# First layer's attention of a two-layer transformer: two phases of two quads per batch, rings of three banks, values matmuls ahead of the second-pass bank

### Which function is being tuned?

```python
def _L0_xattn_ref(key, value, query, mask, Wk, bk, Wq, bq, Wv, bv, Wp, bp):
    N, S, E, H = (2, 256, 128, 16)
    D = E // H
    ...
    q = _heads(query, Wq, bq)
    k = _heads(key, Wk, bk)
    v = _heads(value, Wv, bv)
    scale = 1.0 / jnp.sqrt(jnp.float32(D))
    scores = jnp.einsum('bhsd,bhtd->bhst', q, k) * scale
    scores = jnp.where(mask == 0, jnp.float32(-1000000000000.0), scores)
    probs = jax.nn.softmax(scores, axis=-1)
    ctx = jnp.einsum('bhst,bhtd->bhsd', probs, v)
    ctx = ctx.transpose(0, 2, 1, 3).reshape(query.shape[0], -1, E)
    return ctx @ Wp.T + bp
...
def reference(x, ctx_1024, mask_SxS2_ik0, ...):
    x = x + _L0_xattn_ref(ctx_1024, ctx_1024, _layernorm(x, axis=-1), mask_SxS2_ik0, ...)
    x = x + _L0_ffn_ref(_layernorm(x, axis=-1), ...)
    x = x + _L1_xattn_ref(ctx_1024, _layernorm(x, axis=-1), mask_BxS2_bk0, ...)
    x = x + _L1_ffn_ref(_layernorm(x, axis=-1), ...)
    return x
```

### What does the change do?

A batch is now two phases of two quads. A phase has 16 half steps; in each TensorE writes one score tile (ring of three banks instead of two), multiplies the values of two heads, and then makes the second pass for two heads in one bank (ring of three single banks instead of two double ones). ScalarE weighs two heads at a time, the maxima are raised once per phase and turned and moved two heads at a time. The second pass lags the first by two quads. The keys of the next batch are projected and split early in the batch, but `q_st` and `k_st` are loaded after the first phase; the first three scores of the next batch are written in the last three half steps of this one.

```diff
-STEPS0 = KT + 1
-PER0 = QUADS * STEPS0
-LATER = ((2, 3, 4), (5, 6), (7,), ())
+PAIRS0 = 4 * KT
+PHASE0 = PAIRS0 + 4
+PER0 = 2 * PHASE0
+TILES0 = 2 * HQ
...
-        ps_s = [a.ps(f"ps_s{i}", [P, W]) for i in range(2)]
-        ps_p = [a.ps(f"ps_p{i}", [P, 2, W]) for i in range(2)]
+        ps_s = [a.ps(f"ps_s{i}", [P, W]) for i in range(3)]
+        ps_p = [a.ps(f"ps_p{i}", [P, 2, S]) for i in range(3)]
...
+        def free_slot(step):
+            return max(step - 2, 0)
...
+                sp.wait_ge(sem["k_split"], ONE + done + 1)
+                sp.wait_ge(sem["k_stacked"], ONE + done * STACK)
+                sp.dma_start(k_parts.rearrange("c p k -> p c k"), parts[:, 0, :, :]).then_inc(sem["k_stored"], 16)
+
+                sp.wait_ge(sem["m_zeroed"], ONE + done * QUADS + 2)
...
+            def first_scores(done, half, i):
+                if i == 0:
+                    pe.wait_ge(sem["k_stacked"], ONE + (done + 1) * STACK)
+                    pe.wait_ge(sem["q_stacked"], ONE + (done + 1) * Q_STACK)
+                    pe.wait_ge(sem["m_zeroed"], ONE + done * QUADS + 2)
+                one_score(done, half, i)
...
+            def shifted_scores(done, mask, quad, half, k, pair, step):
+
+                pe.wait_ge(sem["p_act"], ONE + done * PER0 + free_slot(step))
+                bank = ps_p[step % 3]
+                pe.matmul(bank[:], ident_bf[:], mask[:, k, :].unsqueeze(1).broadcast_to([P, 2, S]), start=True,
+                          stop=False)
+                for c in range(2):
+                    h = 4 * quad + 2 * pair + c
+                    mm = pe.matmul(bank[:, c, :], k_st[:, half, h, k * P:(k + 1) * P], q_st[:, half, h, :],
+                                   start=False, stop=(c == 1))
                 mm.then_inc(sem["p_ps"], 1)
 
-            def values(quad, half, k, after):
+            def values(quad, half, k, pair, after):
 
                 pe.wait_ge(sem["p_act"], after)
-                for i in range(4):
+                for i in (2 * pair, 2 * pair + 1):
                     h = 4 * quad + i
...
+                for f in range(2):
+                    mask = maskT[:, wi] if f else mask_kept
+                    side = half if f else 1 - half
+                    for i in range(PAIRS0):
+                        g, k, pair = i // (2 * KT), i // 2 % KT, i % 2
+                        if i == 0:
+                            one_score(done, half, f * TILES0 + 3)
+                        if i < 12:
+                            one_score(done, half, f * TILES0 + i + 4)
+                        elif i > 12 and f == 0:
+                            one_score(done, half, TILES0 + i - 13)
+                        elif i > 12:
+                            first_scores(done + 1, 1 - half, i - 13)
+                        if g == 0 and f == 0:
+                            values(1, 1 - half, k, pair, ONE + done * PER0)
+                        elif g == 0:
+                            values(3, 1 - half, k, pair, ONE + done * PER0 + at_shifted(0, 2 * KT + 2 * k + 1) + 1)
                         else:
...
+                            if k == 0 and pair == 0:
                                 pe.wait_ge(sem["v_sb"], ONE + done + 1)
...
+                                pe.wait_ge(sem["o_sb"], ONE + done * 2 + f + 1)
+                            values((2 + 2 * f) % QUADS, side, k, pair, ONE + done * PER0 + at_shifted(f, 2 * k + 1) + 1)
+
+                        shifted_scores(done, mask, (2 + 2 * f) % QUADS + g, side, k, pair, at_shifted(f, i))
+
+                        if i == 1:
+                            turn_max(done, done * 2 + f, f, (6 + 4 * f) % 8)
+                        if i == 3:
+                            turn_max(done, done * 2 + f, f, (7 + 4 * f) % 8)
+                        if i == PAIRS0 - 2:
+                            turn_max(done, done * 2 + f + 1, f, 4 * f)
+                            turn_max(done, done * 2 + f + 1, f, 4 * f + 1)
...
+                for f in range(2):
+                    for i in range(PAIRS0):
+                        g, k, pair = i // (2 * KT), i // 2 % KT, i % 2
+                        if k == 0 and pair == 0:
+                            act.wait_ge(sem["o_ps"], ONE + done * QUADS + 2 * f + g)
+                            if g == 1:
+                                move_outputs(done * 2 + f)
+                        weigh(done, (2 + 2 * f) % QUADS + g, k, pair, at_shifted(f, i))
...
+                for i in range(TILES0):
+                    reduce_one(wi, i)
+                    if i == 13:
                         merge(at, 0, done * 2 + 1)
...
+                raise_max(done, 0, b)
```

More of the change, by code:

```diff
@@ L456, in l0_attention, with at_shifted, at_turn @@
         Q_STACK = len(Q_GROUPS) * 16
[L458 to L462, removed]
+        def at_shifted(f, i):
+            return f * PHASE0 + i + (i >= 2) + (i >= 4) + 2 * (i == PAIRS0 - 1)
+        def at_turn(f, pair):
+            return f * PHASE0 + (at_shifted(0, 1) + 1, at_shifted(0, 3) + 1, at_shifted(0, PAIRS0 - 2) + 1,
+                                 at_shifted(0, PAIRS0 - 2) + 2)[(pair + 2) % 4]
+        def free_slot(step):
+            return max(step - 2, 0)
         @block.sync
@@ L497, in _ @@
             each_window(sp, live, last, n, window)
-            sp.wait_ge(sem["ctxT_ps"], ONE + sp.snap(n))
+            end = sp.snap(n)
+            sp.wait_ge(sem["k_stacked"], ONE + sp.snap(end * STACK))
+            sp.wait_ge(sem["q_stacked"], ONE + sp.snap(end * Q_STACK))
+            sp.sem_inc(sem["k_stacked"], STACK)
+            sp.sem_inc(sem["q_stacked"], Q_STACK)
+            sp.wait_ge(sem["ctxT_ps"], ONE + end)
             sp.dma_start(ctx_sb[:], ctx_rows[START[-1]:START[-1] + W, :].rearrange(
@@ L540, in clear_max @@
                 none = zeros[SHIFTED, :].unsqueeze(1).broadcast_to([PARTS0, 4, S])
-                pool.wait_ge(sem["p_ps"], ONE + done * PER0 + at_shifted(quad, KT - 1) + 1)
+                pool.wait_ge(sem["p_ps"], ONE + done * PER0 + at_shifted(nth // 2, KT * 2 * (nth % 2 + 1) - 1) + 1)
                 pool.tensor_tensor(q_st[SHIFTED, half, 4 * quad:4 * quad + 4, :], none, none,
@@ L547, in window @@
                 half = c % 2
-                clear_max(done, LAST, 1 - half, 0)
+                clear_max(done, 2, 1 - half, 0)
+                split_keys(done + 1)
+                clear_max(done, 3, 1 - half, 1)
                 if c == 0:
@@ L554, in window @@
                     pool.reg_add(n_moved, n_moved, 1)
[L555 to L558, removed]
+                clear_max(done, 0, half, 2)
+                clear_max(done, 1, half, 3)
             split_keys(0)
@@ L592, in project_values @@
                 mm.then_inc(sem["v_ps"], 1)
[L594 to L601, removed]
-                          start=True, stop=True).then_inc(sem["s_ps"], 1)
@@ L604, in turn_max @@
[L604 to L613, removed]
-                mm.then_inc(sem["p_ps"], 1)
@@ L616, in shifted_scores, with one_score @@
[L616 to L626, removed]
+            def one_score(done, half, i):
+                h, t = i // HQ * 4 + i % 4, i % HQ // 4
+                free = i - 2 if i > 2 else (-1, 0, 0)[i]
+                pe.wait_ge(sem["s_sb"], ONE + done * 2 * TILES0 + free)
+                pe.matmul(ps_s[i % 3][:], q_st[:, half, h, t * P:(t + 1) * P], k_st[:, half, h, :],
+                          start=True, stop=True).then_inc(sem["s_ps"], 1)
@@ new lines, in first_scores, with turn_max @@
+            def first_scores(done, half, i):
[4 more added lines that the diff above has]
+                one_score(done, half, i)
+            def turn_max(done, ready, f, pair):
+                step = at_turn(f, pair % 4)
+                pe.wait_ge(sem["m_ready"], ONE + ready)
+                pe.wait_ge(sem["p_act"], ONE + done * PER0 + free_slot(step))
+                for c in range(2):
+                    for t in range(QT):
+                        column = pair // 2 * HQ + t * 4 + pair % 2 * 2 + c
+                        mm = pe.matmul(ps_p[step % 3][SHIFTED, c, t * P:(t + 1) * P], neg_m[:, column, :], ident_bf[:],
+                                       start=True, stop=True, tile_position=(0, ROWS0))
+                mm.then_inc(sem["p_ps"], 1)
@@ L636, in values @@
                                    tile_position=(0, 32 * i))
-                if k == KT - 1:
+                if k == KT - 1 and pair == 1:
                     mm.then_inc(sem["o_ps"], 1)
@@ L696, in window @@
+                        if f == 0 and i == 1:
                             pe.wait_ge(sem["acc_done"], ONE + done * 2)
                             pe.wait_ge(sem["x_done"], ONE + pe.snap(n_given))
+                            turn_context(done + 1)
+                        if f == 0 and i == 4:
+                            project_keys(done + 1)
+                        if f == 0 and i == 10:
+                            pe.wait_ge(sem["k_sb"], ONE + done + 2)
```

(128 more changed lines are left out.)

31 lines of the change are left out of this document (3 added, 28 removed).

### What did one profiled run look like?

How to read it: one execution, slowest core, us unless ns; L and a number is a source line. 1 busy time by engine, 2 the same in 40 slices (tenths; PEclk the granted TensorE clock), 3 DMA queues, 4 the chain that set the end, 5 groups by cost and what they waited for, 6 DMA issues and landing times. The chain is left out here.

```text
span 2694.6 us, 40091 instructions
## 1 busy us (share of the span) xinstructions
PE 1818.4 (67%) x10908; PEld 1102.2 (41%) x10909; DVE 1148.4 (43%) x3835; ACT 877.8 (33%) x1400; POOL 423.1 (16%) x298
## 2 busy tenths in 40 slices
PE   2247888888888882699999953435666666337771
PEld 1023333333333331477777733425444544224440
DVE  3725555555555652333333324454334334352221
ACT  3024444444444441144444422323323323112110
POOL 1622223222222320000000002333000000004004
PEclk8568899899889995599999986766778878659885
DMA  2123222322322212000000032200100010411112
GB/s 61 48 49 52 42 42 44 50 36 42 52 42 42 46 15 74 0 1 0 0 0 0 0 125 79 93 16 3 34 21 19 20 37 20 153 37 38 39 41 69
DMA packets 89571, 106.56 MB, mean 40 GB/s; under 512 B 12116, under 2 KB 71670, under 8 KB 87286
## 3 DMA queue, kind: packets, MB, share of 16 engines
q1 hardware_dynamic: 82678, 91.14, 14.8%
q10 hardware_dynamic: 4608, 8.39, 0.8%
q0 software_dynamic: 2048, 4.20, 0.6%
HBM read 70.15 MB, written 33.55 MB: 38 GB/s over the span
## 5 line engine op out<-in xcount | busy, mean ns | idle before, releaser
L874 DVE CUSTOM_DVE_ANT_0 masked<-ps_s,mask_bf 128x512 bf16<-128x512 f32 x512 | 339.2, 690 | 321.6 <-PE ps_s L601 309.8
L601 PE MATMUL ps_s<-k_st,q_st 128*128 128x512 bf16 x512 | 193.4, 426 | 148.8 <-DVE m_win L874 89.6
L1160 DVE SCALAR_TENSOR_TENSOR x_sb<-e_ps_y,weight,x_sb 128x128 f32 x512 | 144.2, 344 | 310.9 <-PE e_ps_y L1112 310.9
L1112 PEld LDWEIGHTS e_ps_y<-w,e_hid 128*128 128x128 f32 x2048 | 247.5, 192 | 57.4 <-issue 30.6
L1145 ACT ACTIVATE e_hid<-e_ps_h,b 128x512 f32<-128x512 f32 x256 | 174.8, 687 | 242.9 <-PE e_ps_h L1099 238.4
L1112 PE MATMUL e_ps_y<-w,e_hid 128*128 128x128 f32 x2048 | 248.0, 275 | 0.0
L542 POOL TENSOR_TENSOR q_st<-a_zeros 3x1024 bf16<-3x1024 f32 x64 | 120.7, 1887 | 640.8 <-PE ps_p L625 640.8
L625 PE MATMUL ps_p<-q_st,k_st 128*128 128x256 bf16 x1040 | 213.6, 290 | 0.0
L1099 PE MATMUL e_ps_h<-xlnT,w 128*128 x448 | 210.8, 593 | 0.0
L796 ACT ACTIVATE xln<-ps_p 128x1024 f32<-128x1024 f32 x132 | 135.2, 1024 | 206.7 <-PE ps_p L625 205.9
L796 ACT ACTIVATE probsT<-ps_p 128x1024 f32<-128x1024 f32 x128 | 131.1, 1024 | 187.8 <-PE ps_p L625 187.0
(11 more groups left out here) (328 smaller groups left out, 2908.0 us busy)
## 6 DMA issues: line engine op xcount, KB each, us to landing
k_st<-k_parts SPq DMA_DIRECT2D x128, 128.0 KB
q_st<-q_parts SPq DMA_DIRECT2D x32, 192.0 KB
k_parts<-parts SPq DMA_DIRECT2D x16, 384.0 KB, 2.5
ctx_sb<-in_ctx SPq DMA_DIRECT2D x17, 256.0 KB, 15.7
sorted_x<-zeros SPq DMA_DIRECT2D x8, 512.0 KB, 5.1
sorted_y<-zeros SPq DMA_DIRECT2D x8, 512.0 KB, 5.1
c_rows<-in_ctx SPq DMA_DIRECT2D x16, 256.0 KB, 2.9
v_scratch<-c_v_out ACTq DMA_DIRECT2D x16, 256.0 KB, 2.1
```

Of the source, the lines that this page charges most:

```text
L601: pe.matmul(ps_s[j % 2][:], q_st[:, half, h, t * P:(t + 1) * P], k_st[:, half, h, :], start=True, stop=True).then_inc(sem["s_ps"], 1)
L874: dve.tensor_tensor_reduce(masked[:, j % 2, :], ps_s[j % 2][:], mask_bf[:, j // 4, wi, :], 1.0, NO_MAX, ALU.add, ALU.max, m_win[:, c:c + 1 ...
L1112: mm = pe.matmul(ps_y[e % 2][:, t, :], hid[:, e % 2, half, t * P:(t + 1) * P], w2[:, e, half, :], start=(half == 0), stop=(half == 1))
L1160: dve.scalar_tensor_tensor(x_t, ps_y[e % 2][:, t, :], w_t, x_t, ALU.mult, ALU.add).then_inc(y_added, 1)
```

### How fast was the old version?

| what | value |
|---|---|
| time, median of 3 | 2697.98 us (2694.13 to 2699.0) |
| the profiled execution's own time | 2696.35 us, span 2694.6 us |
| TensorE, VectorE, ScalarE, GpSimd busy over the span | 67%, 43%, 33%, 16% |
| 600 to 700 us: TensorE, VectorE, ScalarE busy | 82.09, 56.59, 44.99 us |
| 600 to 700 us: granted clock of TensorE | 0.91 of full speed |
| two batches' loads of `q_st` start at | 605.54 and 658.97 us |
| `weigh` of 128 x 1024, ScalarE | 1024 ns |
| `move_outputs` of 128 x 512, ScalarE | 0.60 us |
| `clear_max` of 3 x 1024, GpSimd | 1887 ns |

### What was expected?

TensorE was taken as the nearest limit in the first layer's attention, busy about 82 us in 100. About +3.5 us a batch, 56 us over 16, plus about 8 us for the end gave 2760 us, range 2695 to 2830 us.

### What happened to the run time?

Change in run time: +4.2%.

The kernel with the change takes 2812.14 us (2798.95 to 2815.39) against 2698.49 us before: 1.0416 times as long, with a 95% interval of 1.0379 to 1.0452, or about 114 us more.

A forecast was written before the change was run, and what follows sets the result against it.

The forecast's parts named there:

- The main cause: First layer's attention, TensorE: two heads' values take the same time as four's, so halving the step adds near 9 us a batch.
- The step's size: TensorE in attention: half a step 1.25 us, two 2.50 instead of 1.94 us; +0.55 us for each of 16 steps.
- What three banks and longer phases take away: TensorE's waits for VectorE and the maxima in attention: most go, about 6.5 us a batch.
- The values ahead of the second-pass bank: At each quad pair's turn, values wait for ScalarE to weigh a bank and move outputs: about +1.2 us twice a batch.
- The late loads of the keys: Keys' loads start after mid-batch, about 19 us to first score; scores come some 20 us after, so today's wait stays.
- The low clock: TensorE in attention: fewer pauses give back about 1.2 us of low clock a batch.
- the four terms: Per batch: 9 us longer steps, minus 6.5 waits removed, plus 2.4 values waiting, minus 1.2 low clock.
- The ends of the stage: Attention stage: a longer end costs about 8 us, once, beside the 16 batches.
- The way in which it might have been faster: Two heads' values cost little more than half of four: batch about 49 us, kernel about 2640 us; chance of faster 0.16.

### Why the prediction came out on the right side, and what it missed

The prediction was 2760 us, with a range from 2695 to 2830 us, slower; measured were 2812.14 us, 114 us more than before. The direction and the mechanism were right; the forecast rise, 62 us, was little more than half of the measured one.

**The main cause is the one that it named.** The values of four heads had run side by side on four column groups of TensorE, and the change does them two heads at a time with other matmuls between. Two heads fill 0.61 us, as four had filled 0.62 us, so the same work takes TensorE twice as long: the matmuls of the values cover 328.2 us instead of 167.3 us. That cut alone, made in the kernel before, cost 81 us (2772.17 us in one run, against 2690.91 us); undone alone in the changed kernel it gave 83 us back (2728.67 us), and 133 us when the next keys were also loaded in time (2744.11 to 2610.8 us, the latter in one run). The Trainium skill, "TensorE: Matmul & The Clock Gate", section "Measured speedup vs the span model", gives a pack of tiles the time of one matmul plus about 4 ns for each further tile. By that rule two heads take what four take, and the trace agrees with 0.61 and 0.62 us.

**The step's size was a little low.** Half a step (one score, the values of two heads, the second pass of two heads) was put at 1.25 us, 9 us more per batch; the trace has 1.30 us, and two half steps against one whole step of before are 2.6 against 1.94 us, 10.5 us over the 16 steps of a batch. The values start 0.31 us after the full-width matmul ahead of them, and not 0.22 us; the forecast counted this 0.09 us once per whole step, and it comes in every half step.

**What three banks and longer phases take away was put a little high.** The waits of TensorE for VectorE's maxima and for the negated maxima were 102.8 us before and 24.4 us after, 4.9 us per batch instead of the forecast 6.5. The forecast spoke of most of these waits, but 6.5 us in 16 batches is all of the 102.8 us.

**The values ahead of the second-pass bank** were charged 1.2 us twice a batch for ScalarE's moving of the outputs. The trace has 1.17 us each time, 37.7 us in all (some 0.2 us of each are a score whose record is missing). With the second pass ahead of the values the kernel took 2756.74 us, 55 us less, which is more than this wait. The wait fell to 0.2 us, and the turning of the maxima (small matmuls that write them as rows), which then stands behind the values, ran beside them instead of alone. That second part was no miss of the prediction: the kernel before turned its maxima alone too, and their matmuls cover 38.9 us before the change and 46.2 us after it.

**The late loads of the keys** were forecast as "a wait like today's". The wait grew from 37.9 to 50.4 us, 0.8 us per batch, and with the loads of the first two quads started early the kernel took 2744.11 us, 68 us less. More than the wait comes back, because in the 5 us behind a wait of 3.67 us TensorE's granted clock was 0.50 instead of 1.00 (1.2 instead of 2.4 GHz); without these waits TensorE's busy time fell by 12.1 us.

**The low clock** was to give back 1.2 us per batch, a figure for which the prediction shows no row. The mean granted clock of 14 batches rose from 0.92 to 0.95. If it is 1.00 or 0.50 at any moment, 117 us of these batches before and 82 us after ran at 0.50, and half of the difference, 1.2 us per batch, is the most that was given back. This is an estimate from the two means; it fits the term.

**Sum.** Forecast were 3.5 us per batch (the four terms, 9 - 6.5 + 2.4 - 1.2, make 3.7); measured are 58.55 - 52.24 = 6.3 us. The step was 1.5 us too low, the waits taken away 1.6 us too high, the keys' wait 0.8 us too low; all three point the same way and would make 7.6 us, so 1.3 us per batch are not accounted for. The ends of the stage took about 18 us where 8 were forecast. The way in which it might have been faster, two heads' values at little more than half of four's cost, did not happen: they cost the same.

**The three costs do not simply add.** Shorter TensorE work before the next batch's first score went partly into the wait for the keys: with the cut undone that wait rose from 50.4 to 90.4 us. No single undoing brought the old time back; second pass first and early loads together gave 2680.72 us, 0.6% below the kernel before, and the undone cut with early loads 2610.8 us. In that last kernel the waits for the maxima were 37.4 us instead of the 102.8 us of before, and the 37.9 us of waiting for the keys were gone. The first is a gain that the cut of the values consumed; which of the third bank, the longer phases and the maxima raised in larger groups gave it was not separated. The second comes from the early loads, which neither the kernel before nor the change has.

### What carries over to other kernels?

When matmuls run side by side on column groups, a step that uses half of the groups costs the whole, so pipeline stages may be cut by time but not through such a pack; keep the pack together, in every second step if need be. Look for what can stand next to a narrow matmul (here the turned maxima beside the values, on a column group that the values leave free), since the order inside a step decides what overlaps. And when a stage gets shorter, ask which load has a fixed start and will take the saving.

### What did the runs show that was not expected?

Matmuls of different purpose share TensorE when they stand next to each other on different column groups: the values (9 columns each) and the turned maxima (3 columns) started 0.02 us apart and together took 0.56 us to the next score, where the values alone take 0.54 us. This was with the second pass put ahead of the values. The Trainium skill, "TensorEngine Tiling (Array Packing)", section "Key Properties", says that different tiles can work in parallel; the trace agrees, also for two unrelated tensors. It also shows the other side: where the maxima shared a column group with one of the two heads, four of them added 0.22 us, while eight on a group of their own added 0.02 us.

A wait of 3.67 us cost more than itself: for 5 us behind it the granted clock was 0.50, and the two heads' values took 1.03 us instead of 0.61 us. Taking away 50.4 us of such waits gave 68 us. Not every wait cost this much: behind the two shortest, of 2.40 and 2.48 us, the granted clock stayed at 1.00.
